# First loads merged, key tiles normalised by three engines, and the context product with joint weights, in a decoder layer on eight cores

## The chip, the cores and the metric

The kernel runs on all 8 cores of one Trainium2 chip, four cores per sequence of the batch of two. Each core computes every fourth token of its sequence. The cores do not talk to each other. The metric is the device time of the slowest core, in microseconds (us).

## The reference, cut to what matters

The layer has three sublayers, each with a residual. The part that the change touches is the first one and the projection of the second:

```python
x = x + attn_ref(layernorm(x), ...)      # self attention, then 8 tanh iterations, then a feed-forward
x = x + xattn_ref(layernorm(x), ctx, ctx, ...)   # cross attention to 77 context tokens
x = x + ffn_ref(layernorm(x), ...)       # tree-shaped feed-forward

# inside attn_ref, x: (2, 1024, 256), 16 heads of 16
xn = ln(x); q, k, v = split(xn @ qkv_w + qkv_b)
attn = causal_softmax(q @ k.T / 4) @ v
attn = attn @ out_w + out_b
x = x + attn
ctx = attn
for _ in range(8):
    u = tanh(ctx @ w_ctx + xs @ w_x + b_inl)
    ...                                   # xs, vs updated from u
# inside xattn_ref
vh = ctx @ Wv.T + bv;  out = softmax(qh @ kh.T / 4) @ vh @ Wo.T + bo
```

## The kernel before

Everything is written out by hand: each engine has its own program, and semaphores order them. A core holds 256 own tokens (two tiles of 128, `NT = 2`) and all 1024 tokens of its sequence as keys (eight tiles, `KEYS = 8`, in four pieces of two). The 256 features are two tiles (`KT = 2`).

The start. SyncE and ScalarE issue the loads: own tokens, ident, vec, the keys' tokens `x_nat` in four transfers, and the three thirds of `wqkv`. VectorE takes statistics of each tile (`moments`), ScalarE takes the square root (`deviations`), VectorE inverts, ScalarE (pieces 0 to 2) and VectorE (piece 3) normalise. TensorE transposes the tiles (`turn_keys`), ScalarE and VectorE scale them into `xn_t` (`scaled_keys`), and TensorE computes queries (`queries_of`, line 1041) and keys (`keys_of`, line 1012). `keep_warm(n, at)` issues n products with a blank tile, which compute nothing (line 979). ScalarE and VectorE part the queries in a rounded high part and a rest.

The middle. The loop over `SLOTS` at line 1150 sets TensorE's order. Slots 0 to 15 search the maximum of each head (lines 1069 and 1088), reduced by VectorE. From slot 6 on, each slot also has two steps s of the softmax: `scores(s)` (line 1118), the exponential on ScalarE (line 531, here exp(s)), the masking on GpSimd (line 392), and `weigh(s)` (line 1130). Slot 16 is the first without a search. `context_keys` (line 1139) and `context_values` (line 1144) prepare the cross attention in slots 16 and 17.

After it, `attention_out` (line 1183) projects the output token by token and `attention_out_by_feature` (line 1189) feature by feature; the latter gives `ctx_own`, which line 1214 multiplies by `w_ctx` after the transposed second norm (`turn_norm`, line 1204). Then 8 iterations run (line 1232). In the cross attention VectorE divides by the sums, adds the values' bias (line 901) and transposes.

Engines run their own queue strictly in the order of the program; a waiting instruction holds everything behind it.

```python
            for m in range(KT):
                act.activation(ctx_own[:, m], pair_of_blocks(6)[:, m], ACT.Identity, bias=v_("bo", m)).then_inc(ctx_kept, 1)
```

Of the kernel before, what the change touches and what calls it, by code (L numbers as in the profile page):

```python
# [13 lines left out]
F32 = mybir.dt.float32  # L14
# [7 lines left out]
P = 128  # L22
# [12 lines left out]
CTX = 77  # L35
# [16 lines left out]
for _name, _n in [("bq", 2), ("bk", 2), ("bv", KT * 32), ("g_attn", 2), ("b_attn", 2), ("bo", 2), ("g1", 2), ("b1", 2),  # L52
                  ("binl", 2), ("g2", 2), ("b2", 2), ("ffb1", FT), ("xbq", 2), ("xbk", 2), ("xbv", KT * 32),
                  ("parity", 2), ("hmask", 4)]:
    VEC[_name] = (sum(n for _, n in VEC.values()), _n)
# [3 lines left out]
def layer(nc, a, out_t):  # L59
    ctx = ExitStack()  # L60
    with ctx:
# [19 lines left out]
        vec = sb("vec", [P, NVEC])  # L81
        ident = sb("ident", [P, P])
# [4 lines left out]
        rows = sb("rows", [P, 3, D])  # L87
        own_x = sb("own_x", [P, NT, D])
# [12 lines left out]
        offset = sb("offset", [P, KEYS])  # L101
# [3 lines left out]
        wo3 = sb("wo3", [P, 3, KT, D])  # L105
# [23 lines left out]
        xn = sb("xn", [P, NT, D], F32, s_attn)  # L129
# [8 lines left out]
        strip = sb("strip", [P, STRIP], F32, s_attn)  # L138
# [21 lines left out]
        ctx_own = sb("ctx_own", [P, KT, T])  # L160
# [14 lines left out]
        def v_(name, i=0, n=1):  # L175
# [16 lines left out]
        n1_offset, n1_done_act = sem("n1_offset"), sem("n1_done_act")  # L192
# [3 lines left out]
        q_zeroed, q_parted_dve, q_parted_pool = sem("q_zeroed"), sem("q_parted_dve"), sem("q_parted_pool")  # L196
# [29 lines left out]
        xo_parted, xrz_ready, xo_divided, xo_shifted, xo_ready, xo_ps = [  # L226
            sem(n) for n in ("xo_parted", "xrz_ready", "xo_divided", "xo_shifted", "xo_ready", "xo_ps")]
# [46 lines left out]
        CONTEXT_SLOT = HEADS  # L274
# [13 lines left out]
        def _(sp):  # L288
            sp.dma_start(own_x[:], a["own_x"]).then_inc(own_in, 16)
            sp.dma_start(x_nat[:, 0:2], a["x_nat"][:, 0:2]).then_inc(xk_in[0], 16)  # L290
            sp.dma_start(x_nat[:, 4:6], a["x_nat"][:, 4:6]).then_inc(xk_in[2], 16)
            sp.dma_start(wqkv[:, 0], a["wqkv"][:, 0]).then_inc(w_in[0], 16)
            sp.wait_ge(xk_in[1], 16)
            sp.dma_start(wqkv[:, 1], a["wqkv"][:, 1]).then_inc(w_in[1], 16)
            sp.wait_ge(xk_in[3], 16)
            sp.dma_start(causal[:, HALF:SEQ], a["causal"]).then_inc(causal_in, 16)
            sp.dma_start(wqkv[:, 2], a["wqkv"][:, 2]).then_inc(w_in[2], 16)
# [3 lines left out]
            sp.dma_start(wo3[:], a["wo3"]).then_inc(wo3_in, 16)  # L301
# [35 lines left out]
        def _(pool):  # L337
            pool.dma_start(strip[:], a["strip"]).then_inc(strip_in, 16)
# [39 lines left out]
            pool.wait_ge(q_parted_pool, 2)  # L378
# [6 lines left out]
            pool.wait_ge(q_parted_pool, HEADS // 2 - 2)  # L385
# [13 lines left out]
            def wx_by_step(k):  # L399
                pool.wait_ge(wo3_in, 16)  # L400
# [1091 lines left out]
```

## Time and profile before

| | us |
|---|---|
| median of 3 executions | 169.71 (169.71 to 169.98) |
| the profiled execution | 171.59 |
| its span, slowest core (5) | 169.8 |
| spans of the eight cores | 166.5 to 169.8 |
| TensorE busy on core 5 | 154.0 (91%) |
| VectorE busy | 118.5 (70%) |
| ScalarE busy | 95.3 (56%) |
| GpSimd busy | 41.4 (24%) |

### The profile page before, as it was taken

The numbers are of one execution on the slowest core, as the hardware profiler recorded it, in microseconds if no ns is written. First come the engines' busy times: TensorE is split into PE (matmuls) and PEld (weight loads), VectorE is DVE, ScalarE is ACT, GpSimd is POOL, SyncE is SP. The second block draws the span as 40 slices with busy tenths as digits, with TensorE's granted clock in tenths as the row PEclk, the third lists the DMA queues.
The fourth block names the chain that finished last, engine by engine and source line by source line (L and its number), as shares of the span: only waits on it lengthen the run. The fifth ranks groups of instructions, "written<-read, shape, count | busy, mean of one in ns | idle before, by whom it ended". The sixth has DMA issues, their size and how long they took to land.

```text
span 169.8 us, 3094 instructions; the slowest of 8 cores (166.5 to 169.8 us)
## 1 busy us (share of the span) xinstructions
PE 154.0 (91%) x1120; PEld 116.1 (68%) x1120; DVE 118.5 (70%) x284; ACT 95.3 (56%) x192; POOL 41.4 (24%) x69
## 2 busy tenths in 40 slices
PE   7629979999999999987999989999899989999993
PEld 2207625787767767655899956888566636999993
DVE  5757556587878894449388879986667994475672
ACT  3347364664465676855877765776534814574450
POOL 7700038583688644620000003000300000000000
PEclk9985799999999999999999999999999999999999
DMA  5846963848575500008999600000000000000001
GB/s 134 183 156 143 309 256 78 195 102 199 125 176 125 126 4 1 4 0 301 280 288 322 293 4 2 4 0 0 0 0 4 0 0 0 4 0 2 4 0 62
DMA packets 6159, 16.50 MB, mean 97 GB/s; under 512 B 1488, under 2 KB 2304, under 8 KB 5248
## 3 DMA queue, kind: packets, MB, share of 16 engines
q1 hardware_dynamic: 5472, 15.59, 32.4%
q10 hardware_dynamic: 640, 0.69, 1.5%
q8 instruction: 9, 0.15, 0.4%
q14 instruction: 6, 0.05, 0.1%
q0 software_dynamic: 32, 0.02, 0.1%
HBM read 11.26 MB, written 0.26 MB: 68 GB/s over the span
## 4 chain that ended last, share of the span: by engine, by line
PE 70%; DVE 14%; ACT 6%; DMA 5%; issue 2%; ACTq 1%; POOL 1%
PE psum L1232 9%; PE psum L1118 5%; PE psum L1069 5%; DMA x_nat<-in_x_nat 5%; PE psum L972 5%; PE psum L1130 5%; PE psum L974 4%; PE psum L973 4%; PE psum L1029 4%; PE psum L1252 4%; PE psum L1259 4%; PE psum L1012 3%; PE psum L979 3%; PE psum L999 2%; DVE st L790 2%
## 5 line engine op out<-in xcount | busy, mean ns | idle before, releaser
L737 DVE CUSTOM_DVE_ANT_0 psum<-psum,causal 128x1024 f32<-128x1024 f32 x16 | 19.9, 1245 | 3.9 <-PE psum L1069 3.9
L979 PE MATMUL psum<-blank 128*128 128x512 bf16 x72 | 20.4, 418 | 1.2 <-DVE minus L664 1.2
L531 ACT ACTIVATE prob_wide<-psum 128x1024 f32<-128x1024 f32 (+3 forms) x16 | 13.8, 865 | 8.8 <-PE psum L1118 7.7
L1232 PE MATMUL psum<-state,wx_step 128*128 128x128 f32 x128 | 16.7, 283 | 0.5 <-DVE state L826 0.3
L1232 PEld LDWEIGHTS psum<-state,wx_step 128*128 128x128 f32 x128 | 15.4, 191 | 1.7 <-DVE state L829 1.1
L742 DVE CUSTOM_DVE_ANT_0 psum<-psum,causal 128x512 f32<-128x512 f32 x16 | 11.5, 716 | 5.6 <-PE psum L1088 5.6
L442 ACT ACT_TABLE_LOAD x10 | 12.8, 1283 | 2.8 <-issue 2.6
L979 PEld LDWEIGHTS psum<-blank 128*128 128x128 bf16 x72 | 7.4, 106 | 8.7 <-issue 2.6
L1118 PEld LDWEIGHTS psum<-q,k 97*128 97x128 f32 x64 | 11.1, 188 | 3.2 <-ACT prob_wide L531 0.9
L1118 PE MATMUL psum<-q,k 97*128 97x512 f32 (+7 forms) x64 | 12.6, 319 | 0.6 <-ACT prob_wide L531 0.4
L1069 PE MATMUL psum<-k_hi,q_apart 128*128 128x512 f32 x32 | 10.9, 421 | 1.4 <-ACT k_hi L467 0.6
L392 POOL TENSOR_TENSOR prob_wide<-prob_wide,seen 128x128 int32<-128x128 int32 x16 | 7.4, 460 | 13.7 <-ACT prob_wide L531 10.4
L855 DVE TENSOR_TENSOR wt_lo<-wt,wt_hi 128x1024 fp32r<-128x1024 f32 x8 | 9.6, 1224 | 1.1 <-ACT wt_hi L608 1.0
L959 DVE SCALAR_TENSOR_TENSOR masked<-psum,silu 128x512 f32<-128x512 f32 x8 | 5.5, 692 | 6.0 <-PE psum L1375 6.0
L972 PE MATMUL psum<-wt_hi,masked_hi 128*128 128x256 f32 x32 | 9.6, 301 | 0.0
L1130 PE MATMUL psum<-prob_wide,vq 128*32 128x256 f32 (+3 forms) x128 | 8.9, 351 | 0.7 <-POOL prob_wide L392 0.7
L972 PE MATMUL psum<-h_hi,wt_hi 128*128 128x256 f32 x32 | 9.2, 287 | 0.3 <-DVE h_lo L915 0.3
L645 ACT ACTIVATE masked_hi<-masked 128x512 fp32r<-128x512 f32 x8 | 5.1, 633 | 7.8 <-PE psum L974 6.6
L973 PE MATMUL psum<-h_lo,wt_hi 128*128 128x256 f32 x32 | 8.9, 278 | 0.0
L973 PE MATMUL psum<-wt_lo,masked_hi 128*128 128x256 f32 x32 | 8.9, 278 | 0.0
L974 PE MATMUL psum<-h_hi,wt_lo 128*128 128x256 f32 x32 | 8.9, 278 | 0.0
L974 PE MATMUL psum<-wt_hi,masked_lo 128*128 128x256 f32 x32 | 8.9, 278 | 0.0
(161 smaller groups left out, 365.4 us busy)
## 6 DMA issues: line engine op xcount, KB each, us to landing
wt<-in_wt SPq DMA_DIRECT2D x4, 1024.0 KB, 16.5
k<-k_hi SPq DMA_DIRECT2D x16, 128.0 KB
w<-in_w SPq DMA_DIRECT2D x2, 1024.0 KB, 7.9
wx<-in_wx SPq DMA_DIRECT2D x1, 1024.0 KB, 9.8
q<-q_hi SPq DMA_DIRECT2D x16, 64.0 KB
k<-k_lo SPq DMA_DIRECT2D x8, 128.0 KB
wqkv<-in_wqkv SPq DMA_DIRECT2D x3, 256.0 KB, 4.0
wo<-in_wo SPq DMA_DIRECT2D x1, 768.0 KB, 8.2
```

Of the source, the lines that this page charges most:

```text
L442: act.activation(unused[:, column:column + 1], eps, function)
L531: act.activation(prob_of(s, q0), scores_of(s, q0), ACT.Exp, scale=SCALE).then_inc(prob_ready, 1)
L737: dve.tensor_tensor_reduce(scores, scores, causal[:], 1.0, LOW, ALU.add, ALU.max, accum_out=row_max[:, j // 4, j % 4, 1:2]).then_inc(upper ...
L742: dve.tensor_tensor_reduce(bank(lower_bank(j)), bank(lower_bank(j)), causal[:, HALF:SEQ], 1.0, LOW, ALU.add, ALU.max, accum_out=row_max[:, ...
L972: pe.matmul(out, rounded(w_hi), rounded(x_hi), start=start, stop=False, skip_group_check=True)
L973: pe.matmul(out, rounded(w_hi), rounded(x_lo), start=False, stop=False, skip_group_check=True)
L974: return pe.matmul(out, rounded(w_lo), rounded(x_hi), start=False, stop=stop, skip_group_check=True)
L979: pe.matmul(bank(at), blank[:, 0:P], blank[:], start=True, stop=True)
L1069: mm = pe.matmul(bank(6 + c), q_apart[:, m, j % HT, P:T], rounded(k_hi[:, m, c * HALF:(c + 1) * HALF]), start=True, stop=True)
L1118: mm = pe.matmul(place[:, i], k2[0:97, 2 * qd + i, kt * P:(kt + 1) * P], q2[0:97, 2 * qd + i, :, q0:T], start=s % 2 == 0 or i == 0, stop=s ...
L1130: mm = pe.matmul(psum[32 * h:32 * h + 32, 4, q0:T], vq[:, kt, 4 * qd + h], prob_of(s, q0)[:, h // 2, h % 2], start=s % KEYS == 0, stop=s % ...
L1232: mm = pe.matmul(bank(2 + t)[:, m * P:(m + 1) * P], wx_step[:, k, m * P:(m + 1) * P], state[:, n % 2, t, k], start=False, stop=m == KT - 1 ...
```

## The change

1. `first` is one tensor for own tokens, ident, vec and strip, loaded by one transfer. All of `x_nat` is one transfer with rows of 8 KB. `wqkv` comes in two. All are issued by SyncE one behind the other; ScalarE and GpSimd issue none.
2. The own tokens and key tiles 2 and 3 are normalised by ScalarE, key tiles 0 and 1 by GpSimd, 4 to 7 by VectorE. Scaling of the transposed keys is by ScalarE but for the last block. Q's high part of feature tile 0 is written by ScalarE, its first two pieces of `q_apart` by GpSimd. `queries_of(0)` is moved ahead of `turn_keys(0)`, and the warming products change in number.
3. `joint_weights` computes out_w times w_ctx once, in slot 16, and `joint_bias` the bias that goes with it. `context(k, t)` multiplies the attention's output by these, before the second norm. `attention_out_by_feature`, `ctx_own` and line 1214 go. The context keys and values move one slot later.
4. The values' bias of the cross attention is added once to `xvq`, on VectorE, and not to the divided output.

```diff
-            sp.dma_start(own_x[:], a["own_x"]).then_inc(own_in, 16)
-            sp.dma_start(x_nat[:, 0:2], a["x_nat"][:, 0:2]).then_inc(xk_in[0], 16)
-            sp.dma_start(x_nat[:, 4:6], a["x_nat"][:, 4:6]).then_inc(xk_in[2], 16)
-            sp.dma_start(wqkv[:, 0], a["wqkv"][:, 0]).then_inc(w_in[0], 16)
-            sp.wait_ge(xk_in[1], 16)
-            sp.dma_start(wqkv[:, 1], a["wqkv"][:, 1]).then_inc(w_in[1], 16)
-            sp.wait_ge(xk_in[3], 16)
+            sp.dma_start(first[:], a["first"]).then_inc(first_in, 16)
+            sp.dma_start(x_nat[:], a["x_nat"]).then_inc(x_in, 16)
+            sp.dma_start(wqkv[:, 0:2], a["wqkv"][:, 0:2]).then_inc(qk_in, 16)
...
-            pool.dma_start(strip[:], a["strip"]).then_inc(strip_in, 16)
...
+            pool.wait_ge(n1_rs, 2)
+            for kt in range(2):
+                n = NT + kt
+                pool.tensor_scalar(x_nat[:, kt], x_nat[:, kt], mom[:, n, 0:1], rs[:, n:n + 1], ALU.subtract, ALU.mult)\
+                    .then_inc(n1_done_pool, 1)
+            pool.wait_ge(n1_done_pool, 2)
+            pool.wait_ge(q_high, 2)
+            part_queries(0)
+            part_queries(1)
...
+            normal(0)
+            deviations(0)
             act.wait_ge(n1_turned, 1)
...
-            deviations(0)
             deviations(1)
-            normal_keys(0)
+            normal(2)
+            act.wait_ge(q_ps, 1)
+            act.wait_ge(bq_set, 2)
+            keep_queries(0, rounded(q_hi), q_high)
             deviations(2)
-            normal_keys(1)
+            scaled_keys(0, 0)
             deviations(3)
-            normal_keys(2)
-            scaled_keys(0)
-            scaled_keys(1)
+            scaled_keys(0, 1)
+            scaled_keys(1, 0)
...
+            dve.wait_ge(x_in, 16)
+            statistics(0)
+            statistics(1)
+            invert(1)
+            invert(2)
+            statistics(2)
+            statistics(3)
+            invert(3)
+            normal(2)
+            invert(4)
+            normal(3)
...
+                    dve.wait_ge(joint_ps, 1)
+                    dve.tensor_copy(wo_ctx[:], pair_of_blocks(5)).then_inc(joint_kept, 1)
+                    dve.wait_ge(joint_ps, 2)
+                    dve.tensor_tensor(c_bias[:], bank(7)[:, 0:KT], v_("binl", 0, KT), ALU.add).then_inc(joint_kept, 1)
...
-            keep_warm(9, 5)
+            keep_warm(6, 5)
+            queries_of(0)
             turn_keys(0)
-            keep_warm(2, 5)
+            keep_warm(4, 5)
             turn_keys(1)
-            queries_of(0)
+            keep_warm(3, 5)
             turn_keys(2)
...
+                if s == AFTER_SEARCH:
+                    pe.wait_ge(joint_kept, 2)
...
+            def joint_weights():
+
+                pe.wait_ge(wo_in, 16)
+                pe.wait_ge(lower_max, HEADS)
+                for i in range(KT):
+                    for k in range(KT):
+                        mm = pe.matmul(pair_of_blocks(5)[:, i], wo[:, 1, k, i * P:(i + 1) * P], wo[:, 2, k], start=k == 0,
+                                       stop=k == KT - 1)
+                mm.then_inc(joint_ps, 1)
+
+            def joint_bias():
+                for m in range(KT):
+                    for k in range(KT):
+                        mm = pe.matmul(bank(7)[:, m:m + 1], wo[:, 2, k, m * P:(m + 1) * P], v_("bo", k), start=k == 0,
+                                       stop=k == KT - 1)
+                mm.then_inc(joint_ps, 1)
...
             attention_out(0, 0)
             attention_out(0, 1)
-            attention_out_by_feature(0)
+            context(0, 0)
+            context(0, 1)
             attention_out(1, 0)
+            context(1, 0)
             attention_out(1, 1)
-            attention_out_by_feature(1)
+            context(1, 1)
+            keep_warm(3, 6)
```

AFTER_SEARCH is 22. Three places show how rows move. TensorE's first rows before (blank is the warming product, x_nat the key tiles, xn the own tokens, wqkv the projections):

```order
L979 MATMUL psum<-blank 128x512 x10
L989 MATMUL psum<-ident,xn 128x128 x4
L979 MATMUL psum<-blank 128x512 x9
L999 MATMUL psum<-ident,x_nat 128x128 x4
L979 MATMUL psum<-blank 128x512 x2
L999 MATMUL psum<-ident,x_nat 128x128 x4
L1041 MATMUL psum<-xn_t,wqkv 128x256 x2
L999 MATMUL psum<-ident,x_nat 128x128 x8
L1012 MATMUL psum<-xn_t,wqkv 128x512 x4
```

and now, where `first` holds ident and `res` the normalised own tokens:

```order
L966 MATMUL psum<-blank 128x512 x12
L974 MATMUL psum<-first,res 128x128 x4
L966 MATMUL psum<-blank 128x512 x6
L1028 MATMUL psum<-xn_t,wqkv 128x256 x2
L986 MATMUL psum<-first,x_nat 128x128 x4
L966 MATMUL psum<-blank 128x512 x4
L986 MATMUL psum<-first,x_nat 128x128 x4
L966 MATMUL psum<-blank 128x512 x3
L986 MATMUL psum<-first,x_nat 128x128 x8
L999 MATMUL psum<-xn_t,wqkv 128x512 x4
```

The queries (128x256 from wqkv) moved from behind the second pair of transposed key tiles to ahead of the first, and more warming products lie between the transpositions.

ScalarE's rows of the start before, from the first square root (sd) on:

```order
L488 ACTIVATE sd<-mom,small 128x2
L489 ACTIVATE sd_own<-mom,small 128x2
L493 ACTIVATE xn_t<-psum,vec 128x256 x2
L448 ACTIVATE sd<-mom,small 128x2 x2
L454 ACTIVATE x_nat<-x_nat,offset,rs 128x256 x2
L448 ACTIVATE sd<-mom,small 128x2
L454 ACTIVATE x_nat<-x_nat,offset,rs 128x256 x2
L448 ACTIVATE sd<-mom,small 128x2
L454 ACTIVATE x_nat<-x_nat,offset,rs 128x256 x2
L460 ACTIVATE xn_t<-psum,vec 128x512 x2
```

and now:

```order
L492 ACTIVATE sd<-mom,small 128x2
L493 ACTIVATE sd_own<-mom,small 128x2
L458 ACTIVATE res<-first,offset,rs 128x256 x2
L449 ACTIVATE sd<-mom,small 128x2
L498 ACTIVATE xn_t<-psum,first 128x256 x2
L449 ACTIVATE sd<-mom,small 128x2
L458 ACTIVATE x_nat<-x_nat,offset,rs 128x256 x2
L478 ACTIVATE q_hi<-psum,bq_apart,first 128x256 x2
L449 ACTIVATE sd<-mom,small 128x2
L464 ACTIVATE xn_t<-psum,first 128x512
L449 ACTIVATE sd<-mom,small 128x2
L464 ACTIVATE xn_t<-psum,first 128x512 x2
```

Two of the three pairs of normalised key tiles are gone; q_hi is new, and the last two square roots stand behind q_hi and behind the first scaling of transposed keys (128x512).

TensorE's rows of slots 16 and 17 before, from the weighing of steps 18 and 19 on:

```order
L1130 MATMUL psum<-prob_wide,vq 32x224 x4
L1130 MATMUL psum<-prob_late,vq 32x64 x4
L1139 MATMUL psum<-ctx_t,wx 128x77 x4
L1118 MATMUL psum<-q,k 128x320 x2
L1118 MATMUL psum<-q,k 128x256 x2
L1130 MATMUL psum<-prob_wide,vq 32x192 x4
L1130 MATMUL psum<-prob_late,vq 32x96 x4
L1144 MATMUL psum<-wx,ctx_t 77x256 x2
L1118 MATMUL psum<-q,k 128x512 x2
L1118 MATMUL psum<-q,k 128x64 x2
```

and now:

```order
L1117 MATMUL psum<-prob_wide,vq 32x224 x4
L1117 MATMUL psum<-prob_late,vq 32x64 x4
L1135 MATMUL psum<-wo 128x256 x4
L1142 MATMUL psum<-first,wo 128x1 x4
L1105 MATMUL psum<-q,k 128x320 x2
L1105 MATMUL psum<-q,k 128x256 x2
L1117 MATMUL psum<-prob_wide,vq 32x192 x4
L1117 MATMUL psum<-prob_late,vq 32x96 x4
L1126 MATMUL psum<-ctx_t,wx 128x77 x4
L1105 MATMUL psum<-q,k 128x512 x2
L1105 MATMUL psum<-q,k 128x64 x2
L1117 MATMUL psum<-prob_wide,vq 32x160 x4
L1117 MATMUL psum<-prob_late,vq 32x128 x4
L1148 MATMUL psum<-wx,ctx_t 77x256 x2
```

The joint products (128x256 from wo, 128x1) stand ahead of scores(22) where the context keys stood, and the context keys and values stand one slot later.

## Rows read from the trace of the kernel before

**Rows 1.** All cores' spans and mean granted clock: cores 0, 2 and 5.
```profile
core 0: 166.8 us, clock 1.000
...
core 2: 168.2 us, clock 0.990
...
core 5: 169.8 us, clock 0.980
```

**Rows 2.** Timelines of cores 0, 2, 5 (start, duration, engine): first upper search.
```profile
19.75 0.71 PE L1069 MATMUL psum<-k_hi,q_apart 128*128 128x512 f32 x2 [0.64 <-ACT k_hi L467]
...
21.43 0.71 PE L1069 MATMUL psum<-k_hi,q_apart 128*128 128x512 f32 x2 [0.64 <-ACT k_hi L467]
...
23.17 0.70 PE L1069 MATMUL psum<-k_hi,q_apart 128*128 128x512 f32 x2 [0.64 <-ACT k_hi L467]
```

**Rows 3.** The same: second key pair lands; core 5's first key transposition.
```profile
9.11 0.43 DVE L669 BATCH_NORM_STATS2 stats<-x_nat 128x6 f32<-128x256 f32 x1 [1.24 <-DMA x_nat<-in_x_nat]
...
9.58 0.43 DVE L669 BATCH_NORM_STATS2 stats<-x_nat 128x6 f32<-128x256 f32 x1 [1.72 <-DMA x_nat<-in_x_nat]
...
10.08 0.43 DVE L669 BATCH_NORM_STATS2 stats<-x_nat 128x6 f32<-128x256 f32 x1 [2.21 <-DMA x_nat<-in_x_nat]
...
12.67 1.12 PE L999 MATMUL psum<-ident,x_nat 128*128 128x128 f32 x4 [3.23 <-ACT x_nat L454]
```

**Rows 4.** Granted clock: the page's slices of core 5; window of core 2.
```profile
PEclk9985799999999999999999999999999999999999
...
13.00:14.00 1.00, 1.00 (x5) 0.49 (x4) 0.78 (x6) 1.00 (x3) 0.00 (x0) 0.50 1.02 256
```

**Rows 5.** Busy time by window, core 5 (PE, PEld, DVE, ACT, POOL, PEclk, DMA).
```profile
62.00:67.00 5.00, 4.95 (x55) 3.81 (x56) 3.07 (x11) 2.98 (x8) 2.70 (x6) 1.00 0.00 1
...
67.00:72.00 5.00, 4.67 (x68) 3.38 (x69) 2.31 (x8) 4.51 (x11) 2.42 (x6) 1.00 0.00 0
```

**Rows 6.** Chain that ended last, core 5, before the iterations (start, us, what).
```profile
80.10 1.79 PE psum L1214 x16
```

**Rows 7.** The same chain, end of the cross attention: first two of three additions.
```profile
133.64 0.51 DVE divided L901 x2
...
135.55 0.30 DVE divided L901
```

**Rows 8.** Core 5: GB/s moved by slice; window of the third microsecond.
```profile
GB/s 134 183 156 143 309 256 78 195 102 199 125 176 125 126 4 1 4 0 301 280 288 322 293 4 2 4 0 0 0 0 4 0 0 0 4 0 2 4 0 62
...
2.00:3.00 1.00, 1.00 (x4) 0.44 (x3) 1.00 (x1) 0.39 (x1) 1.00 (x1) 1.00 0.74 235
```

**Rows 9.** Timeline of core 0: statistics of two tiles, normalisation of two tiles.
```profile
10.45 0.42 DVE L669 BATCH_NORM_STATS2 stats<-x_nat 128x6 f32<-128x256 f32 x1
...
11.00 0.39 DVE L669 BATCH_NORM_STATS2 stats<-x_nat 128x6 f32<-128x256 f32 x1
...
13.50 0.73 DVE L684 TENSOR_SCALAR x_nat<-x_nat,mom,rs 128x256 f32<-128x256 f32 x2
```

**Rows 10.** GpSimd's tensor_scalar by source line, core 5 (ns min/median/max).
```profile
L396 POOL TENSOR_SCALAR base<-own_x,mom,rs_own x2: 1220/1224/1227, 42.0 to 44.1; 128x256 f32<-128x256 f32 x2
L401 POOL TENSOR_SCALAR wx_step<-wo x2: 852/854/857, 54.2 to 56.8; 128x256 f32<-128x256 f32 x2
```

**Rows 11.** Chain of core 5, values' products: four instructions of 256 columns.
```profile
32.54 0.86 PE psum L1029 x4
```

**Rows 12.** Timeline of core 5, slots 16 to 18: context keys, scores(22), scores(24).
```profile
63.53 1.12 PE L1139 MATMUL psum<-ctx_t,wx 128*128 128x77 f32 x8
...
64.45 0.77 PE L1118 MATMUL psum<-q,k 97*128 97x320 f32 x4
...
66.54 0.95 PE L1118 MATMUL psum<-q,k 97*128 97x512 f32 x4
```

**Rows 13.** Timeline of core 5 at the second norm: transpositions, first states.
```profile
79.14 0.96 PE L1204 MATMUL psum<-ident,xh 128*128 128x128 f32 x4 [1.05 <-DVE xh L798]
...
79.62 1.36 DVE L810 TENSOR_SCALAR state<-psum,g_scaled,b_scaled 128x128 f32<-128x128 f32 x4
```

More of the change, by code:

```diff
@@ L78, in pair_of_blocks @@
             return psum[:, i, :].rearrange("p (b n) -> p b n", b=2)
-        vec = sb("vec", [P, NVEC])
-        ident = sb("ident", [P, P])
+        first = sb("first", [P, NT * D + P + NVEC + STRIP])
+        own_x = first[:, 0:NT * D].rearrange("p (t d) -> p t d", t=NT)
+        ident = first[:, NT * D:NT * D + P]
+        vec = first[:, NT * D + P:NT * D + P + NVEC]
+        strip = first[:, NT * D + P + NVEC:NT * D + P + NVEC + STRIP]
         blank = sb("blank", [P, BANK], BF16)
@@ L691, in _ @@
-            dve.wait_ge(n1_rs, 1)
-            for t in range(NT):
-                normalize(t, own_x[:, t], xn[:, t])
+            invert(0)
+            dve.wait_ge(x_in, 16)
[9 more added lines that the diff above has]
+            normal(3)
+            dve.wait_ge(n1_turned, 5)
+            dve.tensor_scalar(xn_t[:, 1, T + HALF:T + SEQ], bank(7), v_("g_attn", 1), v_("b_attn", 1), ALU.mult, ALU.add)\
+                .then_inc(xn_more, 1)
@@ L726, in _ @@
-            dve.wait_ge(q_high, 2)
-            dve.wait_ge(q_zeroed, KT)
-            for pair in range(2):
-                dve.tensor_copy(q_apart[rows_of_pair(pair), 0, 2 * pair:2 * pair + 2], q_hi[rows_of_pair(pair), 0])\
-                    .then_inc(q_parted_dve, 1)
             dve.wait_ge(masks_set, 1)
@@ L897, in cross_norm @@
                 dve.wait_ge(xo_divided, i1)
[L898 to L904 removed]
+                dve.transpose(o_t[:, m0:m1, t * P:(t + 1) * P], divided[:, m0:m1, t * P:(t + 1) * P]).then_inc(xo_ready, 1)
             def cross_res(t):
@@ L1171, in _ @@
                         weigh(s - 2)
+                if j == HEADS:
+                    joint_weights()
+                    joint_bias()
                 if j == CONTEXT_SLOT:
@@ L1457 @@
     shared = {
-        "vec": np.concatenate([vec[n].astype(np.float32) for n in VEC], 1),
-        "ident": np.eye(P, dtype=np.float32),
-        "rows": np.stack([np.tile(f[n][None], (P, 1)) for n in (A + "out_b", A + "ff_b2", X + "bo")], 1),
+        "rows": np.stack([np.tile(f[n][None], (P, 1)) for n in (A + "out_b", A + "ff_b2", X + "bo", X + "bv")], 1),
         "wqkv": tiles(f[A + "qkv_w"]).reshape(P, KT, 3, D).transpose(0, 2, 1, 3),
-        "wo3": np.stack([tiles(w) for w in (f[A + "out_w"][features_in_turn], f[A + "w_ctx"], f[A + "w_x"])], 1),
+        "wo": np.stack([tiles(w) for w in (f[A + "out_w"][features_in_turn], f[A + "out_w"][features_in_turn].T, f[A + "w_ctx"],
+                                           f[A + "w_x"])], 1),
         "w1": tiles(f[A + "ff_w1"]), "w2": tiles(f[A + "ff_w2"]),
@@ L1474 @@
         own = {
-            "own_x": tiles(x[j::SHARE]), "x_nat": tiles(x), "ctx_t": tiles(f["ctx_1024"][b].T),
+            "first": np.concatenate([tiles(x[j::SHARE]).reshape(P, -1), np.eye(P, dtype=np.float32),
+                                     *(vec[n].astype(np.float32) for n in VEC),
+                                     np.where(part <= SHARE * np.arange(STRIP)[None] + j, 0.0, LOW).astype(np.float32)], 1),
+            "x_nat": tiles(x), "ctx_t": tiles(f["ctx_1024"][b].T),
             "causal": hidden,
-            "strip": np.where(part <= SHARE * np.arange(STRIP)[None] + j, 0.0, LOW).astype(np.float32),
         }
```

223 lines of the change are left out of this document (90 added, 133 removed).

## The prediction

> **What bounds the kernel now.** I read the cores' spans first, because the metric is the slowest core. [rows 1] has three of the eight: 166.8, 168.2 and 169.8 us; the page is of the last. That execution took 171.59 us, so 1.8 us lie around the span. It is 1.9 us above the median of 169.71. With the same 1.8, the slowest core of a median execution spans 167.9 us.
>
> What separates the cores lies in the first 23 us. [rows 2] has the first instruction of the upper search (line 1069) on these cores: 19.75, 21.43, 23.17 us. Subtracted from the spans, 147.0, 146.8 and 146.6 us remain. From that point on the cores agree. So my frame is: time = start of the search + 146.8 + 1.8, and a median's slowest core starts near 21.1.
>
> Next the start itself. VectorE gets the second pair of key tiles when they land, at 9.11, 9.58 and 10.08 us [rows 3]. From there to line 1069 core 0 needs 10.64 us and core 5 needs 13.09. The difference is TensorE's clock: core 5's TensorE waited 3.23 us, until 12.67, for ScalarE's normalised keys [rows 3], and the page's clock row falls to 5 and 7 tenths in the slices from 12.7 to 21.2 us [rows 4], where the lower level, 1.2 GHz, reads 0.50. Core 2 has 0.50 too in 13 to 14 us [rows 4]; at core 0's pace it would start at 20.2 and started 1.2 later.
>
> In the remainder the windows show TensorE busy 4.95 of 5 us in 62 to 67, with ScalarE at 2.98, and 4.67 in 67 to 72, with ScalarE at 4.51 [rows 5]. The search and most of the softmax are bound by TensorE, its end by ScalarE. The chain of waits names two more places that the change touches: 1.79 us of line 1214, the context product, right before the iterations [rows 6], and three additions of line 901, 0.51, 0.30 and again 0.30 us [rows 7].
>
> **Part 1, the start.** `first` is 774 columns of 4 bytes on 128 partitions, 0.40 MB; with the tokens it is 1.45 MB. By the page's slices of 4.2 us, 134, 183 and 156 GB/s moved in the first three, where the small rows of ident, vec and strip are under way and ScalarE's and SyncE's transfers mix, and 309 in the fifth, with rows of 3 to 8 KB [rows 8]. I take the 235 KB that had moved by 3.0 us [rows 8], then 300 KB per us, and an estimated 0.4 us until the semaphore is seen: `first` at 4.2 us and all tokens at 7.5. The bounds are 309 and 235 per us: 7.3 and 8.6.
>
> By the Trainium skill, "DMA: Bandwidth & Descriptors", section Bandwidth, a transfer of 1 MB keeps the engines busy for 6.15 us, and its rule asks for transfers of 1 MiB and more. An estimate from it would be a landing past 7.4 us, and the sum would stay as it is. No run here has timed such a transfer alone.
>
> An earlier landing is worth what the work behind it leaves. Before, tiles were measured while others travelled; now eight wait for one semaphore. I schedule core 0's durations, from a landing at 7.5:
> - VectorE measures tiles 0 to 3, 0.55 us each (two start at 10.45 and 11.00 [rows 9]), until 9.7.
> - ScalarE, meanwhile: `normal(0)` until 7.3, `deviations(0)` at 8.6, the own tokens' scaling (two of 0.5) until 9.9, `deviations(1)`, `normal(2)` until 11.6.
> - GpSimd starts on tiles 0 and 1 at 9.9. Line 396 is the same operation on the same shape, 1.22 us; line 401, with constants, 0.85 [rows 10]. I take 1.22, so it ends at 12.4.
> - TensorE: `queries_of(0)` 10.0 to 10.9, now ahead of `turn_keys(0)` (12.4 to 12.9); four warming products of 0.21; `turn_keys(1)` at 13.75.
> - ScalarE: `scaled_keys(0, 0)` needs that, 14.2 to 14.95, and `deviations(3)` is queued behind it, to 15.2. VectorE normalises tiles 6 and 7 (0.73 [rows 9]) until 16.1. That wait of VectorE for ScalarE is new.
> - `turn_keys(3)` ends at 16.6, the keys' products take 8 instructions of 0.43, twice the 0.215 of 256 columns [rows 11], to 20.05; `high_keys(1)` 0.7; the search starts at 20.9.
>
> Landing to search is 13.4 us against 10.64, and the landing is 1.6 to 2.6 earlier. The spread of landings in [rows 3] is 1.0; for the slowest of eight cores I add 0.6: 21.5. Term: 21.5 less 21.1 to 21.2, +0.3. On core 5 of the profile it is 23.17 to 21.5, -1.7, nearly all of it clock.
>
> Q's high part on ScalarE (two of 0.5) lies in its wait for GpSimd's tiles and costs nothing; without that cover, 1.0. q_apart's first pairs on GpSimd end by 14.2, under the key products.
>
> **Part 2, joint weights.** They go into slot 16, on the bound engine. `joint_weights` is 4 f32 products of 256 columns; line 1029 shows two such in 0.86 us [rows 11], so 1.72. `joint_bias` is 4 products of one column, 8 instructions, a shape that no row has. Line 1139's eight with 77 columns take 0.92 us from their start to the next operation's [rows 12]; that is the nearest, and I take 0.8. Above it stands 1.7 (as 256 columns), below it 0.2. `scores(22)` then waits for `joint_kept` 2, TensorE to VectorE and back, about 0.5. So scores(22) start 3.0 us after slot 16's weighing, where line 1139 stood 0.92: at 66.6 instead of 64.45 [rows 12], 2.15 late. The context keys (0.92) now follow them; scores(24) come at 68.75 instead of 66.54 [rows 12]. The context values (0.8) now stand ahead of scores(26), which makes 3.0. ScalarE takes xk after them, and exp(26) starts 3.1 late; xvq, now VectorE's, would have freed 0.35 of ScalarE ahead of exp(24) only. Behind it the order is the old one, with the idle 0.33 of 67 to 72 won back in part. Cost +2.95, the bounds 1.7 (bias and wait hidden) and 3.9.
>
> **Part 3, the context product** leaves the place between norm and iterations for TensorE's time before the norm. There line 1189 goes (8 instructions of 0.215), as long as the 16 of 0.107 that come, and TensorE still idles 1.05 us before line 1204 [rows 13]. Line 1232 began when line 1214 ended, at 81.9. Now it needs VectorE's first two states, four of 0.34 from 79.62 [rows 13]: 80.35. ScalarE's copies of c_sb fit between its two roots and ahead of the Tanh table, loaded by 80.8, first needed at 81.4. Gain 1.45; without that cover, 0.3 less.
>
> **Part 4, the values' bias** moves into xvq on VectorE, where nothing waits. Line 901 with its hand-overs is 0.53, 0.32 and 0.33 us of chain; the third group may then wait 0.1 for TensorE's. Gain 1.07.
>
> **Sum.** 169.71 + 0.3 + 2.95 - 1.45 - 1.07 = 170.4 us. From the profiled execution: 171.59 - 1.7 + 2.95 - 1.45 - 1.07 = 170.3.
>
> **Rivals.**
> (a) The clock. In the new order TensorE idles from 9.2 to 10.0 and from 10.9 to 12.4 with one query product between. Core 5 was granted 0.50 after its 3.23 us. If one core of eight falls, the seven warming products on the path double. Price 1.2 (core 2) to 2.0 (nearer core 5): 171.2 to 172.4. Against it: neither gap alone is as long. Chance 0.22.
> (b) The other side, faster: the joint products fill holes in slots 16 to 21. For it: ScalarE paces 67 to 72, and TensorE idles 0.33 there. Against it: 4.95 of 5 where they stand. It decides the sign where part 2 costs under 1.9; at 1.7 the time is 169.1. Chance 0.18.
> (c) A faster start: GpSimd at 0.85 (0.7 us) and tokens at 7.3 (0.2): 169.5, and less where the landings spread less than 0.6. Chance 0.2.
> The Trainium skill, "SBUF — State Buffer", on the shared port pair, has a VectorE instruction with a single SBUF input and no two-port mode leave GpSimd alone, and statistics are of that kind; line 396's second run overlapped a reduction from PSUM. By that rule (c) gains, and no run here shows it.
> (d) The merge moves no landing, the bytes being the bound: tokens at 8.6, 171.0 at most. It lies inside the forecast.
>
> **How the numbers follow.** A measurement of this kernel tells about 0.2%, 0.34 us, from no change. The forecast with (d), 169.9 to 171.2, has 0.4, of which 0.33 slower and 0.07 same. (a) 0.22 slower. (b) 0.18 faster. (c) 0.1 faster, 0.08 same, 0.02 slower. Sum: 0.28 faster, 0.15 same, 0.57 slower. The range leaves out the outer tenth of (b) with (c) below and of (a) above: 168.7 to 172.0.
>
> **What would show it.** Right: tokens near 7.5; GpSimd's second tile ending near 12.4 and releasing `turn_keys(0)`; VectorE waiting for ScalarE's last deviation until 15.2; the upper search at 20.9 on a core at full clock; then 147.2 us to the end instead of 146.8; scores(22) released by VectorE; exp(26) some 3 us later counted from the search's start; the iterations 0.75 us after the first state's write. Wrong: a remainder under 146.3 (joint work hidden), or a start under 20 us.

## The result, and the profile after

The changed kernel takes 174.03 us (median of 5 runs, 173.98 to 174.63); the kernel before, run beside it, 169.98. The ratio is 1.0224, with a 95% interval of 1.0192 to 1.0255: 2.2% slower. The forecast was 170.4 us, with a range up to 172.0. The direction was right; the time lies 3.6 us off and outside the range. In most runs further down, and in the kernel before run beside them, TensorE's granted clock was 0.81 from about 100 us on, so ratios compare like with like, a remainder (the time from the upper search to the end) is read only from cores with a mean clock of 0.98 or more, and the first 24 us, which this does not touch, are read from all eight cores.

In the changed kernel the upper search is line 1054 and the iterations are line 1233. First the spans of the fastest and the slowest core, and then the first upper search of both, from their timelines (start, duration, engine and line).

```profile
core 5: 170.0 us, clock 0.990
...
core 7: 171.9 us, clock 0.980
```

```profile
22.48 0.70 PE L1054 MATMUL psum<-k_hi,q_apart 128*128 128x512 f32 x2 [0.64 <-ACT k_hi L471]
...
24.41 0.71 PE L1054 MATMUL psum<-k_hi,q_apart 128*128 128x512 f32 x2 [0.64 <-ACT k_hi L471]
```

The profiled execution took 174.02 us, so 2.1 lie around the span of 171.9 (before: 1.8). The search starts at 22.5 to 24.4 us, where it started at 19.7 to 23.2 [rows 2]. Behind it 147.2 to 147.55 us follow, where 146.6 to 147.05 did. A median execution of the kernel before, 169.98, has its slowest start at an estimated 21.4 (less 1.8 around the span and 146.8 of remainder). Against that the 4.0 us are 3.0 of start, 0.7 of remainder, and 0.3 around the span.

**The start.** Core 7, the slowest: VectorE's first key statistics show the landing, TensorE's rows the way from there to the keys. They answer to [rows 3].

```profile
8.98 0.43 DVE L672 BATCH_NORM_STATS2 stats<-x_nat 128x6 f32<-128x256 f32 x1 [3.18 <-DMA x_nat<-in_x_nat]
...
11.53 1.10 PE L1028 MATMUL psum<-xn_t,wqkv 128*128 128x256 f32 x4 [2.60 <-ACT xn_t L498]
13.96 1.11 PE L986 MATMUL psum<-first,x_nat 128*128 128x128 f32 x4 [1.33 <-POOL x_nat L369]
14.87 1.91 PE L966 MATMUL psum<-blank 128*128 128x512 bf16 x4
16.57 1.06 PE L986 MATMUL psum<-first,x_nat 128*128 128x128 f32 x4
17.43 1.49 PE L966 MATMUL psum<-blank 128*128 128x512 bf16 x3
18.71 1.39 PE L986 MATMUL psum<-first,x_nat 128*128 128x128 f32 x8
19.94 3.60 PE L999 MATMUL psum<-xn_t,wqkv 128*128 128x512 f32 x8
```

The same places on core 5, and then the windows of core 7 (busy us of PE, PEld, DVE, ACT, POOL; the column behind them is the granted clock, then DMA share and GB/s).

```profile
11.33 1.10 PE L1028 MATMUL psum<-xn_t,wqkv 128*128 128x256 f32 x4 [0.43 <-ACT xn_t L498]
13.76 0.66 PE L986 MATMUL psum<-first,x_nat 128*128 128x128 f32 x4 [1.32 <-POOL x_nat L369]
...
17.52 0.66 PE L986 MATMUL psum<-first,x_nat 128*128 128x128 f32 x4 [0.72 <-DVE x_nat L693]
18.01 3.60 PE L999 MATMUL psum<-xn_t,wqkv 128*128 128x512 f32 x8
```

```profile
10.00:12.00 2.00, 0.47 (x2) 0.47 (x3) 1.48 (x9) 1.39 (x4) 0.53 (x1) 1.00 1.06 290
12.00:14.00 2.00, 0.67 (x4) 0.24 (x3) 1.86 (x9) 1.93 (x5) 1.91 (x2) 0.65 1.07 377
14.00:16.00 2.00, 2.00 (x7) 1.26 (x8) 1.48 (x4) 0.26 (x2) 1.21 (x2) 0.50 0.94 311
16.00:18.00 2.00, 2.00 (x8) 1.31 (x7) 0.00 (x0) 0.75 (x2) 0.00 (x0) 0.50 0.96 348
18.00:20.00 2.00, 2.00 (x12) 1.53 (x11) 0.90 (x3) 0.95 (x4) 0.00 (x0) 0.64 0.80 242
```

The tokens landed at 8.98 us, on the other cores at 8.42 to 9.03. TensorE idled 2.60 us, did the first query products, and idled 1.33 us until GpSimd's two tiles were there. From about 12.6 to 19.4 us its clock was granted at 0.50, the level of 1.2 GHz, and on that stretch four transpositions take 1.1 us instead of 0.66 and seven warming products 3.4 us instead of 1.8. Core 5 had 0.50 earlier, from 8 to 11.3 us, when its warming products ran slowly in a wait that is there anyway; it was at full clock from there on, and needs 13.70 us from landing (8.78) to search. The other seven had 0.50 somewhere between 12 and 19 us and need 14.8 to 15.6.

GpSimd on core 7 behaved as worked out, and VectorE waits for ScalarE's last deviation: 2.62 us on core 7, where TensorE is slow, and 1.10 on core 5 at full clock (the third row).

```profile
11.47 2.44 POOL L369 TENSOR_SCALAR x_nat<-x_nat,mom,rs 128x256 f32<-128x256 f32 x2 [5.19 <-DVE rs L680]
...
18.24 0.17 DVE L680 RECIPROCAL rs<-sd 128x2 f32<-128x2 f32 x1 [2.62 <-ACT sd L449]
...
16.53 0.17 DVE L680 RECIPROCAL rs<-sd 128x2 f32<-128x2 f32 x1 [1.10 <-ACT sd L449]
```

**The middle.** Core 7 again, slot 16 and the second norm; these rows answer to [rows 12], [rows 13] and [rows 6].

```profile
64.85 1.99 PE L1135 MATMUL psum<-wo 128*128 128x256 f32 x8
66.68 0.95 PE L1142 MATMUL psum<-first,wo 128*128 128x1 f32 x8
67.88 0.80 PE L1105 MATMUL psum<-q,k 97*128 97x320 f32 x4 [0.25 <-DVE c_bias L759]
...
84.89 2.02 PE L1233 MATMUL psum<-state,wx_step 128*128 128x128 f32 x16
```

```profile
84.06 1.37 DVE L803 TENSOR_SCALAR state<-psum,g_scaled,b_scaled 128x128 f32<-128x128 f32 x4
```

The first product of the iterations before, on core 5, whose first state is in [rows 13]:

```profile
81.82 2.02 PE L1232 MATMUL psum<-state,wx_step 128*128 128x128 f32 x16
```

Counted from the search, the first state is written at 59.57 to 59.65 us on the eight cores, before at 56.45 to 56.51: slot 16 with what follows it costs 3.1. The iterations start 0.83 us after the state, before 2.20, so moving the context product gave 1.37. At the end of the cross attention, from the first division to the residual, 3.53 us pass instead of 4.56: 1.03 from the additions that are gone.

### The profile page after: what moved, and what is told of

It is laid out like the page before. It is cut to its first block, busy times and chain, and to the rows that moved or that the text cites. A ratio compares the mean times of both kernels' runs of the same rounds, so it can differ in the third digit from the quotient of the medians.

```text
span 171.9 us, 3119 instructions; the slowest of 8 cores (170.0 to 171.9 us)
## 1 busy us (share of the span) xinstructions
PE 156.9 (91%) x1137; PEld 117.8 (68%) x1137; DVE 116.2 (68%) x277; ACT 94.8 (55%) x190; POOL 44.2 (26%) x72
## 2 busy tenths in 40 slices
DMA packets 5263, 16.86 MB, mean 98 GB/s; under 512 B 1376, under 2 KB 1920, under 8 KB 4096
## 4 chain that ended last, share of the span: by engine, by line
PE 73%; DVE 12%; DMA 5%; ACT 4%; issue 2%; POOL 2%; ACTq 0%; SPq 0%; POOLq 0%; DVEq 0%
PE psum L1233 9%; PE psum L1105 6%; PE psum L1054 5%; PE psum L1117 5%; PE psum L959 5%; DMA x_nat<-in_x_nat 5%; PE psum L961 4%; PE psum L966 4%; PE psum L960 4%; PE psum L1016 4%; PE psum L1253 4%; PE psum L1260 4%; PE psum L999 3%; PE psum L1310 2%; DVE st L783 2%
## 5 line engine op out<-in xcount | busy, mean ns | idle before, releaser
L966 PE MATMUL psum<-blank 128*128 128x512 bf16 x81 | 24.4, 435 | 1.2 <-DVE minus L667 1.2
L1233 PEld LDWEIGHTS psum<-state,wx_step 128*128 128x128 f32 x128 | 15.4, 191 | 2.1 <-DVE state L822 1.1
L966 PEld LDWEIGHTS psum<-blank 128*128 128x128 bf16 x81 | 8.7, 110 | 9.9 <-issue 4.0
L1105 PE MATMUL psum<-q,k 97*128 97x512 f32 (+7 forms) x64 | 12.6, 319 | 0.8 <-ACT prob_wide L537 0.4
L443 ACT ACT_TABLE_LOAD x10 | 12.8, 1283 | 0.9 <-PEq L1483 0.7
## 6 DMA issues: line engine op xcount, KB each, us to landing
wx<-in_wx SPq DMA_DIRECT2D x1, 1024.0 KB, 13.9
```

The lines of the kernel that those rows point to most:

```text
L443: act.activation(unused[:, column:column + 1], eps, function)
L966: pe.matmul(bank(at), blank[:, 0:P], blank[:], start=True, stop=True)
L1105: mm = pe.matmul(place[:, i], k2[0:97, 2 * qd + i, kt * P:(kt + 1) * P], q2[0:97, 2 * qd + i, :, q0:T], start=s % 2 == 0 or i == 0, stop=s ...
L1233: mm = pe.matmul(bank(2 + t)[:, m * P:(m + 1) * P], wx_step[:, k, m * P:(m + 1) * P], state[:, n % 2, t, k], start=False, stop=m == KT - 1 ...
```

## The experiments

Each run gives eight starts, and ratios are to the kernel before, run beside it.

**Does the loss divide as the cores' times say?** Two kernels were run twice. One is the kernel before with part 4 alone:

```
+ dve.tensor_tensor(xvq[0:CTX, :, 0:HD], ...values of the context..., rows[0:CTX, 3], ALU.add)
- act.activation(xvq..., ACT.Copy)
- dve.tensor_tensor(by_query(divided[:, m, ...]), ..., bias, ALU.add)
```

> The kernel before with part 4 alone (the values' bias added once to xvq by VectorE, line 901's additions gone). If the terms of the prediction add, the time falls by 1.07 us, 0.6%, the upper search starts where it did, and the remainder is 145.7 us instead of 146.8. Rival: the transposition behind the additions waits for TensorE anyway, and only 0.3 to 0.5 us come out.

> The kernel before with part 4 alone, a second time. If the terms of the prediction add: 1.07 us less, 0.6%, by a remainder of 145.7 us instead of 146.8. Rival: the additions were half hidden, and 0.3 to 0.5 us come out.

The first run had no core above a clock of 0.932 and tells nothing of the remainder. The second has cores with 0.99:

```profile
core 4: 165.6 us, clock 0.990
core 5: 166.9 us, clock 0.989
```

Core 4 starts the search at 20.07, so 145.53 us remain; the four cores have 145.42 to 145.53, against a middle value of 146.77 before. Part 4 gives 1.3 us by these remainders. Of that, 1.02 lie in the cross attention and 0.1 ahead of the first state, where ScalarE lost an instruction; the other 0.15 is not placed. The prediction's 1.07 was right in kind and a little small. Its rival fell.

The other is the changed kernel's start with the rest of before:

> The changed kernel's loads and start (part 1) with the middle and the end of before. Theory: the start carries 3 us or more: search on the slowest core at 24 to 24.5 us, remainder 146.7, so 173 to 173.5 us, 1.8 to 2.1% over before. Rival: start and middle interact, and this one stands under 1% over before.

> The changed kernel's loads and start (part 1) with the middle and the end of before, a second time. Theory: the start carries 3 us or more: search on the slowest core at 24 to 24.5 us, remainder 146.7, so 173 to 173.5 us, 1.8 to 2.1% over before. Rival: start and middle interact, and this one stands under 1% over before.

Ratio of the first run 1.0239 (1.009 to 1.0388). The remainders of its cores 2 and 3 are 146.74 and 146.82, those of the second run's cores 4 and 5 146.64 and 146.79; sixteen starts lie between 22.36 and 25.16 us. The start carries the loss, and it leaves the rest alone.

**The middle alone**: the loads and the start of before, parts 2, 3 and 4 as changed.

```
+ joint_weights(); joint_bias()          # slot HEADS
+ context(0, 0); context(0, 1); ...      # ahead of the norm, from wo_ctx
- attention_out_by_feature(k); the product from ctx_own behind the norm
```

> The kernel before's own loads and start, with parts 2, 3 and 4 (joint weights, context product ahead of the norm, values' bias). Theory: the change's loss lies almost wholly in the first 24 us, so here the search starts as before and the remainder is 147.2 to 147.5 us instead of 146.8: 0.4 to 0.7 us, 0.2 to 0.4% over the kernel before. Rival: the joint weights cost more than the shift that I read, hidden in the changed kernel by its late start (loads of weights have landed by then); then the remainder is 148 or more.

Measured: ratio 1.0037 (0.9974 to 1.0101), profiled run 170.82 us, remainders 147.31 to 147.47 on all eight cores, starts of 18.75 to 21.57. The slot's cost is the same 3.1 us (first state 59.59 to 59.67 after the search) without the late start; the rival fell. A first form of this kernel did not fit: a buffer needed 4096 bytes of each partition of SBUF where 3904 were left. The one that ran lays `xn` into `res4`, as the changed kernel does.

**Where the start loses.** Four edits of it, run side by side.

> The changed kernel with 12 warming products instead of 6 ahead of the first query product, and 5 more behind it, so that TensorE idles less while it waits for the key tiles. Theory A (late landing, then the clock at 1.2 GHz while twenty transpositions and warming products stand on the path): the tokens land at 8.4 to 9.0 us as in the changed kernel, the granted clock stays at 1.00 from 12 to 20 us, the search starts 13.4 to 13.9 us after the landing instead of 14.8 to 15.6, and the time falls by 1.2 to 1.8 us below the changed kernel's, to 172.2 to 172.8. Rival B (the queues of ScalarE and GpSimd set the start, the clock only looks low): the landing-to-search time stays at 15 us and the time at 174, or above it by the products that were added.

```
- keep_warm(6, 5)            + keep_warm(12, 5)
  queries_of(0)                queries_of(0)
                             + keep_warm(5, 5)
```

Core 7 of this kernel (timeline, then a window with the granted clock):

```profile
11.31 1.10 PE L1028 MATMUL psum<-xn_t,wqkv 128*128 128x256 f32 x4 [0.67 <-ACT xn_t L498]
12.25 1.24 PE L966 MATMUL psum<-blank 128*128 128x512 bf16 x5
13.73 0.66 PE L986 MATMUL psum<-first,x_nat 128*128 128x128 f32 x4 [0.24 <-POOL x_nat L369]
...
22.46 0.70 PE L1055 MATMUL psum<-k_hi,q_apart 128*128 128x512 f32 x2 [0.64 <-ACT k_hi L471]
```

```profile
14.00:16.00 2.00, 2.00 (x15) 1.31 (x14) 1.30 (x3) 0.54 (x2) 1.20 (x2) 1.00 1.04 381
```

Core 7 landed at 8.75. Landing to search is 13.70 or 13.71 us on seven cores and 14.02 on one, where the changed kernel had 13.70 on one and 14.8 to 15.6 on seven. Eleven added products made this way 1.1 to 1.9 us shorter: theory A holds for the clock, and rival B falls. The time does not show the gain: the ratio is 1.0199 (1.0149 to 1.025), where the theory gave 1.013 to 1.017 and the changed kernel has 1.0224. In the profiled run core 5 landed at 10.00 only and starts at 23.70, against 24.41 for the slowest core of the changed kernel.

Filling TensorE's idle time thus brought the clock back. How long TensorE idles does not decide it alone: in the kernel with the middle alone, cores 3 and 4 waited equally long ahead of their first key transposition, and only core 4 fell. Here are both cores, each with a later window.

```profile
11.97 0.66 PE L999 MATMUL psum<-ident,x_nat 128*128 128x128 f32 x4 [2.54 <-ACT x_nat L455]
14.00:16.00 2.00, 2.00 (x14) 1.52 (x13) 1.46 (x4) 1.70 (x4) 0.00 (x0) 1.00 0.90 179
...
11.97 0.65 PE L999 MATMUL psum<-ident,x_nat 128*128 128x128 f32 x4 [2.53 <-ACT x_nat L455]
14.00:16.00 2.00, 2.00 (x7) 1.53 (x7) 1.31 (x3) 1.24 (x3) 0.00 (x0) 0.50 0.86 143
```

What makes the difference between such cores was not found.

> The kernel before with the merged loads alone; normalisation, queues and order as before. Statistics now start with all tiles at 8.4 to 9.0 us, so the second pair is measured from 9.6 to 10.1 instead of from 9.1 to 10.1. Theory A: the merge by itself costs 0 to 0.5 us, the search starts at 20 to 21.5 us with the remainder 146.8, time 169.7 to 170.5. Rival C (the late landing is the whole loss of the start): the search starts at 23 us or later on most cores, 172 us or more.

Ratio 1.0128 (1.0084 to 1.0173). Landings 8.61 to 9.26. Landing to search is 11.70 on two cores at full clock and 12.7 to 13.9 on the six that had 0.50 in places; before it is 10.64 at full clock. So the merge by itself takes 1.06 us from the way behind the landing, because four tiles are measured behind it instead of two (0.55 each [rows 9]), and gives 0.5 to 0.8 by the earlier landing. It then loses to the clock on six cores, where the kernel before lost on three; that TensorE's later work is the reason is argued, not shown. My expectation of 0 to 0.5 us was too low: it left the clock out. Rival C falls too, with starts of 20.4 to 23.1.

> The changed kernel with SyncE waiting for the tokens' semaphore before it issues the first weights and all that follows. Theory: the token transfer waits for its slowest queue while the later transfers, issued right behind it, take part of the bandwidth; alone it lands at 7.3 to 7.8 us instead of 8.4 to 9.0, the weights then come at 10 to 10.5, and the search starts 0.5 to 1.2 earlier if the clock holds. Rival: the transfer is slow by itself, it lands at 8.4 us or later even when nothing follows it, and the time rises by the weights' delay, 0.5 us or more.

```
  sp.dma_start(x_nat[:], a["x_nat"]).then_inc(x_in, 16)
+ sp.wait_ge(x_in, 16)
  sp.dma_start(wqkv[:, 0:2], ...)
```

Landings 8.27 to 8.89 us, 0.2 us earlier than in the changed kernel at best. Ratio 1.0316 (1.0245 to 1.0386), the weights coming later. The rival holds: the bandwidth that the followers take is not what makes the tokens late. Core 7's windows, with nothing behind the tokens:

```profile
2.00:3.00 1.00, 1.00 (x4) 0.44 (x3) 1.00 (x1) 0.21 (x2) 1.00 (x3) 1.00 1.07 363
3.00:4.00 1.00, 1.00 (x4) 0.31 (x3) 0.74 (x2) 0.00 (x0) 1.00 (x1) 1.00 1.06 271
4.00:5.00 1.00, 1.00 (x4) 0.40 (x3) 0.72 (x4) 0.18 (x1) 0.99 (x2) 1.00 1.28 262
5.00:6.00 1.00, 0.66 (x4) 0.10 (x1) 0.33 (x2) 0.75 (x3) 0.96 (x4) 1.00 0.69 115
6.00:7.00 1.00, 0.30 (x3) 0.30 (x4) 0.00 (x0) 0.65 (x2) 0.28 (x2) 1.00 0.87 229
7.00:8.00 1.00, 1.00 (x8) 0.58 (x7) 0.00 (x0) 0.00 (x0) 0.00 (x0) 1.00 0.54 156
```

From 2 to 8 us this core moved 1.40 MB, the sum of its six windows, or 233 KB per us, and from 3 to 8 us 207 per us. The last microsecond moves 156 with half of the engines' time, as the transfer runs out; VectorE starts on the tokens at 8.55. The Trainium skill, "DMA: Bandwidth & Descriptors", section Bandwidth, has a transfer of 1 MB keep the engines busy for 6.15 us. Here 7.1 to 7.7 us pass from the issue of the 1 MB to its landing, but with the 0.39 MB of `first` ahead of it in the same queue, so the two figures do not measure the same thing, and no run here has the megabyte alone.

> The changed kernel with the last deviation ahead of the first key scaling in ScalarE's queue, which takes away VectorE's wait of 2.62 us before it normalises tiles 6 and 7. Theory A: TensorE, busy at 1.2 GHz, is what the search waits for, and the search starts within 0.3 us of where it did. Rival B: that wait was on the path, and the search starts 1 us or more earlier.

```
- scaled_keys(0, 0)
  deviations(3)
+ scaled_keys(0, 0)
```

Ratio 1.0256 (1.0199 to 1.0313); landing to search is 12.77 on the core that kept its clock and 14.2 to 15.5 on the others. Core 4, the one at full clock:

```profile
15.82 0.73 DVE L693 TENSOR_SCALAR x_nat<-x_nat,mom,rs 128x256 f32<-128x256 f32 x2
...
17.37 3.60 PE L999 MATMUL psum<-xn_t,wqkv 128*128 128x512 f32 x8
```

At full clock VectorE's wait was on the path and cost 0.93 us (13.70 to 12.77), as core 5's 0.72 us of TensorE's waiting for line 693 shows above: rival B, nearly to its size. At 1.2 GHz the gain depends on how long the clock stays down. Cores with 0.50 for about 3 us have 14.2 to 14.4, where such cores of the changed kernel have 14.8 to 15.2; those with it for about 7 us have 14.7 to 15.5 instead of 15.4 and 15.6. The slowest core gains little, as theory A has it, and the ratio does not show the edit.

**What else is in the 13.70.**

> The changed kernel with tiles 0 and 1 normalised by VectorE (0.73 us) instead of GpSimd (2.44 us); everything else as changed. Theory: of the 2.0 us that lie between 11.70 (the kernel before with merged loads) and 13.70 (the changed one) from landing to search at full clock, 0.93 was the last deviation's place in ScalarE's queue, and GpSimd's tiles are the rest or part of it. But with the deviation still behind the first key scaling, the path runs through VectorE's wait, so here the gain is small where the clock holds: 13.0 to 13.7; TensorE's first key transposition comes 1.2 to 1.8 us earlier, 3.2 to 3.8 us after the landing instead of 4.98. Rival: GpSimd is the whole path, 12.2 or less.

> The changed kernel with both: tiles 0 and 1 on VectorE and the last deviation ahead of the first key scaling, and 12 warming products ahead of the first query product and 2 behind it, to hold the clock. Theory: the two places in the new order are the whole 2.0 us, and the clock is the rest; landing to search is 11.5 to 12.0 us on every core, the search starts at 20.0 to 21.0, the remainder is 147.45. Against the kernel before that is 0 to 0.4% slower, which is the middle's 0.66 us and nothing else. Rival: something else of the new order (Q's high part on ScalarE, the query product ahead) holds it, and it stays at 12.5 us or more.

```
- pool.tensor_scalar(x_nat[:, kt], ...)   # tiles 0 and 1
+ normal(0)                               # VectorE, behind invert(1)
```

The first gives 12.78 to 12.80 on the four cores at full clock, below the 13.0 to 13.7 expected and above the rival's 12.2; the second 12.79 or 12.80 on all eight, as its rival said. Each edit alone takes 0.9 us, together they take no more. The second kernel took 178.88 to 179.24 us, against 177.64 in the one like execution of the kernel before, about 0.8% more where 0 to 0.4% was expected. In the second, VectorE is the pacer: core 3 waits for its tiles twice,

```profile
16.24 0.66 PE L981 MATMUL psum<-first,x_nat 128*128 128x128 f32 x4 [0.52 <-DVE x_nat L687]
17.09 0.66 PE L981 MATMUL psum<-first,x_nat 128*128 128x128 f32 x4 [0.18 <-DVE x_nat L687]
```

because VectorE measures all eight tiles behind the landing and normalises six. My theory of two places that add up fell: 0.92 is one or the other, and 1.09 of the new order (12.79 against 11.70) stays with the division of the tiles, whichever of the two engines has the first pair. In the kernel before ScalarE has six of the eight. That this last 1.09 is VectorE's four or six tiles is read from these rows; no kernel gave ScalarE its six back in the new order.

**Tokens in four transfers.**

> The changed kernel with the tokens in four transfers of 2 KB rows on SyncE's queue, one semaphore each, VectorE measuring pair by pair. Theory: the single semaphore is what moved all eight measurements behind the last packet; with four, the last pair lands within 0.4 us of where all of them landed (8.4 to 9.0) but six tiles are measured by then, and the search starts 1 to 2 us earlier (22 to 23 us). Rival: transfers of 256 KB are slower than one of 1 MB, the last pair lands at 9.5 us or later, and the start does not move.

Core 4 of this kernel:

```profile
6.62 0.43 DVE L673 BATCH_NORM_STATS2 stats<-x_nat 128x6 f32<-128x256 f32 x1 [0.50 <-DMA x_nat<-in_x_nat]
...
10.50 0.43 DVE L673 BATCH_NORM_STATS2 stats<-x_nat 128x6 f32<-128x256 f32 x1 [0.82 <-DMA x_nat<-in_x_nat]
```

Where VectorE waited for the third pair it landed at 10.1 to 10.5 us, later than all eight tiles in one transfer of 8 KB rows (8.4 to 9.0), and the rival is right on that. The search still starts at 20.8 to 24.1 us. The three cores that kept their clock behind the first query products start at 20.78 to 21.66, 0.8 to 1.7 ahead of core 5 of the changed kernel (22.48); VectorE has four tiles measured by 8.8 even on core 4. The five with 0.50 there start at 22.90 to 24.14, against 23.21 to 24.41, and the slowest core gains 0.3. So the edit trades a later landing for an earlier beginning, and what single cores gain beyond that is their clock.

**A version that beats both.**

> The kernel before with part 4 alone and 13 warming products instead of 9 ahead of the first key transposition. Theory A (the clock costs 1.2 us and more on single cores of the kernel before, too): every core starts the search 10.65 to 11.1 us after the landing of its second pair, so the slowest at 20.5 to 21.1 us, remainder 145.5, spans of 166.2 to 166.6 on a die that nothing else disturbs: 1.0 to 1.5 us less than before. Rival: the four products only delay the transpositions, and the slowest core gains nothing beyond part 4's 1.3.

> The kernel before with part 4 and 13 warming products, a second time, beside the two others. Expected: 10.65 us from landing to search on every core again, and 0.8 to 1.0% less than before.

```
- keep_warm(9, 5)      # line 1045 of before, ahead of turn_keys(0)
+ keep_warm(13, 5)
```

Ratio 0.9917 (0.9882 to 0.9951). Landing to search is 10.64 or 10.65 on all eight cores of the first run, the slowest start 20.47. In the second it is that on six; cores 4 and 5, with a clock of 0.81 from about 5 us on, have 11.85. No core of the two runs has 0.50 in its start. By the first run's ratio it is 0.8% faster than before and, by the two ratios, about 3% faster than the changed kernel, beside which it was not run; the second run took 175.09 to 176.75 us, against 177.64.

How much of the 0.8% the four products give is not shown. Part 4 alone has one execution at full clock, 168.50 us against 169.99 to 171.28 of the kernel before, which is as much. What the products show is in the starts: 20.47 on the slowest core of the first run, where part 4 alone had 21.03 and 21.54.

> The kernel before's order of work, with part 4, 13 warming products, the small loads merged into one, and the tokens in four transfers in the order in which they are measured, all on SyncE. If the landing of the last pair is at 8.5 to 9 us and the second pair's 0.5 to 1 us earlier, the search starts at 19 to 20 us on every core: 0.5 to 1.5 us ahead of the kernel with part 4 and warming alone. Rival: the first transfer of 0.4 MB ahead of the tokens delays the own tokens and the first pair, and nothing is gained over that kernel.

Ratio 0.9917 (0.985 to 0.9984), starts 19.07 to 21.2. The best cores start 0.4 earlier, but core 0 needed 12.0 from its landing; on the slowest core nothing is gained, as the rival said.

## Why the prediction was wrong

By its own steps, on core 7: 7.5 + 13.4 + 0.6 = 21.5 was forecast, and 8.98 + 13.70 + 1.73 of clock = 24.41 came. Of the 3.6 us that the time is off, about 2.7 are the start, 0.3 the remainder, 0.3 lie around the span, and 0.3 are the kernel before, which took 169.98 this time instead of 169.71.

- **The landing failed first.** The step "then 300 KB per us" took a rate from a later slice of the page where large rows move undisturbed. With nothing behind the tokens, 413 KB had moved by 3 us, more than the 235 taken, and from there only 207 per us: tokens at 8.4 to 9.0 instead of 7.5. Even the bound of 8.6 was short on six of eight cores. Rival (d), that the merge moves no landing, was the better reading, and it belonged in the centre. The 0.4 us until the semaphore is seen had no row behind it, and no run shows it by itself; and `first` comes out of that step at 3.9, not 4.2 (core 7 had it at 3.87).
- **The clock failed most.** The sum put it at nothing. Rival (a) had the mechanism, the price (1.2 to 2.0; measured 1.1 to 1.9) and the place, but a chance of 0.22 for one core of eight, and it came on seven. Its argument was that neither gap is as long as core 5's 3.23 us. The kernel before already spoke against it: cores 2 and 4 fell to 0.50 behind shorter waits, and core 4, which was not read, needs 12.00 us from landing to search instead of 10.64.

```profile
12.18 0.73 PE L999 MATMUL psum<-ident,x_nat 128*128 128x128 f32 x4 [2.74 <-ACT x_nat L454]
...
11.83 0.66 PE L999 MATMUL psum<-ident,x_nat 128*128 128x128 f32 x4 [2.39 <-ACT x_nat L454]
```

- **The two misses hang together.** `deviations(0)`, which stands ahead of the own tokens' scaling on ScalarE, waits for the landing, so a landing 1.5 us late made the forecast idle time of 0.8 us before `queries_of(0)` into 2.60. The second wait, until GpSimd's tiles, was forecast at 1.5 and was 1.33. No run landed the tokens at 7.5, so that the clock would have held with them is argued, not shown. (The lower price of rival (a), 171.2 us, also does not follow: 170.4 + 1.2 is 171.6.)
- **Landing to search** at full clock, 13.4 forecast, was 13.70; GpSimd's tiles took 1.22 each, TensorE waited 1.32 for them, and VectorE waited 1.10 for the last deviation. Rival (c) hoped for 0.85. By the Trainium skill, "SBUF — State Buffer", section Who interferes with whom, a VectorE instruction with at most one SBUF input and outside the two-port modes does not contend with GpSimd. Here 1.22 was the time beside the statistics too, the same as in [rows 10], so there was no contention to be rid of; 0.85 is the time of the form with constants.
- **Part 2**: +2.95 forecast, 3.1 here and in the kernel with the middle alone. `joint_weights` took 1.83 to the next operation and `joint_bias` 0.95. Rival (b) fell.
- **Part 3**: 1.45 forecast, 1.37 measured. **Part 4**: 1.07 forecast, 1.03 in its place and 1.3 alone. The remainder grew by 0.7 where the sum had 0.43, and 0.3 us more lie around the span; the cause of those was not looked for.

## What to carry to other kernels

One semaphore for all tiles turns work that overlapped with the transfer into work behind it; count that work before counting the bytes' gain. An order that makes TensorE wait can be priced twice, by the wait and by the clock behind it, and on nearly all cores at once when the wait is built into the order (seven of eight here). Eleven products that nobody needs, put into the waits, took 1.1 to 1.9 us off the way from landing to search on those cores, and the value at full clock stayed 13.70. Read every core before giving such a risk its chance: the kernel before had it on three of eight. When a forecast has a late arrival and a long idle time as separate risks, ask whether one causes the other.

## What was not expected

Landing to search is the same to 0.03 us on nearly every core that keeps its clock (10.65, 11.70, 12.8, 13.70 in four orders), so one core at full clock prices an order. And the rate of the loads dips in the sixth microsecond, to 164 KB per us on core 7 of the changed kernel and to 115, with 0.69 of the engines' time used, where nothing followed the tokens; what takes it was not found.
